# First statistics of all tiles made in the fill, both norms on ScalarE, row lengths as a product of two powers

**Profile.** The page is one execution under the profiler, slowest core; times in us unless marked ns, Lnnn a source line. Parts: engine busy times, 40 slices in busy tenths (PEclk is TensorE's granted clock), DMA queues, the critical chain, the costliest instruction groups (busy, mean ns, idle before and its releaser), DMA issues.

```text
span 654.8 us, 20781 instructions
## 1 busy us (share of the span) xinstructions
PE 505.5 (77%) x7377; PEld 416.6 (64%) x7377; DVE 463.4 (71%) x1400; ACT 297.0 (45%) x789; POOL 327.5 (50%) x335
## 2 busy tenths in 40 slices
PE   2448897787877787768842639999989989899990
PEld 1325665565655555556631339999989989898560
DVE  5555679999999999997645526766565575654497
ACT  3214555456656545564432305554645455454310
POOL 5000011555565555545475633777777777777300
PEclk9667889799999999998785779999999999899995
DMA  8889888646766454540000014544444544531395
GB/s 294 266 231 271 261 264 239 175 131 190 195 193 199 121 134 114 127 135 21 22 19 7 9 53 126 155 128 126 121 136 149 165 130 144 158 112 34 134 350 168
DMA packets 80681, 98.32 MB, mean 150 GB/s; under 512 B 12081, under 2 KB 58959, under 8 KB 80480
## 3 DMA queue, kind: packets, MB, share of 16 engines
q1 hardware_dynamic: 66544, 82.92, 42.8%
q0 software_dynamic: 9216, 12.02, 6.0%
q10 hardware_dynamic: 4848, 2.40, 1.3%
HBM read 50.00 MB, written 54.30 MB: 159 GB/s over the span
## 4 chain that ended last, share of the span: by engine, by line
PE 36%; DVE 8%; issue 5%; POOL 4%; DMA 2%; ACT 1%; POOLq 0%; DVEq 0%; ACTq 0%
PE banks L941 16%; PE banks L967 10%; POOL expert_slots L429 3%; PE banks L952 3%; DMA pair_results<-yout,yidx 2%; PE banks L914 2%; PE banks L917 2%; PE banks L924 1%; DVE x_all L1270 1%; DVE mx L1014 1%; DVE rload L1264 1%; PE banks L758 1%; PE banks L849 1%; ACT yout L664 1%; DMA xg<-expert_slots 0%
## 5 line engine op out<-in xcount | busy, mean ns | idle before, releaser
L511 POOL DMA_INDIRECT pair_results<-yout,yidx x160 | 162.1, 1013 | 68.5 <-issue 36.9
L429 POOL DMA_INDIRECT expert_slots<-xfe,sidx x128 | 126.1, 985 | 120.4 <-DVE mx L1014 50.6
L941 PE MATMUL banks<-xgT_parts,wgu_parts 128*128 128x320 f32 x768 | 133.3, 322 | 5.9 <-DVE hact L1278 5.3
L941 PEld LDWEIGHTS banks<-xgT_parts,wgu_parts 128*128 128x128 f32 x768 | 115.2, 192 | 9.2 <-DVE hact L1278 7.3
L548 ACT ACTIVATE pt<-banks 128x512 f32<-128x512 f32 x128 | 69.5, 596 | 80.9 <-PE banks L739 80.6
L1014 DVE TENSOR_REDUCE mx<-banks 128x8 f32<-128x1024 f32 x64 | 78.0, 1219 | 25.5 <-PE banks L708 25.5
L1278 DVE TENSOR_TENSOR hact<-hact,banks 128x320 f32<-128x320 f32 x128 | 56.9, 480 | 54.7 <-ACT hact L645 53.5
L664 ACT ACTIVATE yout<-banks,ypair 128x128 f32<-128x128 f32 x160 | 44.9, 372 | 76.2 <-PE banks L967 71.5
L967 PE MATMUL banks<-wdn,hact 128*128 128x128 f32 x640 | 76.6, 275 | 1.2 <-DVE hact L1278 1.2
L967 PEld LDWEIGHTS banks<-wdn,hact 128*128 128x128 f32 x640 | 75.0, 192 | 1.4 <-issue 1.4
L645 ACT ACTIVATE hact<-banks 128x320 f32<-128x320 f32 x128 | 53.7, 452 | 44.0 <-PE banks L941 42.6
(11 more groups left out here) (144 smaller groups left out, 912.7 us busy)
## 6 DMA issues: line engine op xcount, KB each, us to landing
expert_slots<-fill SPq DMA_DIRECT2D x32, 325.0 KB, 6.5
xg<-expert_slots SPq DMA_DIRECT2D x32, 325.0 KB
pair_results<-zero SPq DMA_DIRECT2D x32, 256.0 KB
rload<-pair_results SPq DMA_DIRECT2D x16, 512.0 KB, 5.5
kS<-rotated_keys SPq DMA_DIRECT2D x32, 240.0 KB
qS<-rotated_queries SPq DMA_DIRECT2D x32, 192.0 KB
wgu<-in_L_ffn_wg_dram SPq DMA_DIRECT2D x32, 128.0 KB
wgu<-in_L_ffn_wu_dram SPq DMA_DIRECT2D x32, 128.0 KB
```

Source lines behind the costliest of these rows:

```text
L429: g.indirect_dma_start(out=slots_d, out_offset=bass.IndirectOffsetOnAxis(ap=sidx[:, m % NB, j, k:k + 1], axis=0), in_=xfe[:, m % NB, j, k, ...
L511: g.indirect_dma_start(out=pairs_d, out_offset=bass.IndirectOffsetOnAxis(ap=yidx[:, c, j:j + 1], axis=0), in_=yout[:, c, j, :], in_offset= ...
L941: last = mm(bank[2 + 2 * w + h][:, 0:CH], wgu_parts[:, e.b, wp, w, h * P:(h + 1) * P], xgT_parts[:, e.b, xp, ch * CH:(ch + 1) * CH], start ...
```

**Timings so far.**

| what | value |
|---|---|
| time, median of 3 (lowest, highest) | 654.47 us (653.07, 655.56) |
| profiled execution: time, span | 656.58 us, 654.8 us |
| TensorE busy | 505.5 us (77%) |
| VectorE busy | 463.4 us (71%) |
| ScalarE busy | 297.0 us (45%) |
| GpSimd busy | 327.5 us (50%) |

**Task.**

```python
def _layernorm(x, axis=-1, eps=1e-05):
    m = jnp.mean(x, axis=axis, keepdims=True)
    v = jnp.var(x, axis=axis, keepdims=True)
    return (x - m) / jnp.sqrt(v + eps)
...
    qkv = x @ Wqkv                       # x: 4 x 1024 x 128 float32; 16 heads of 8
    ...
    q, k = _apply_rope(q, k)
    ...
    allowed = (dist <= 0) & (dist >= -(w - 1))          # w = 64
    scores = jnp.einsum('bhqd,bhkd->bhqk', q, k) / jnp.sqrt(jnp.float32(d))
    scores = jnp.where(allowed[None, None], scores, -jnp.inf)
    weights = jax.nn.softmax(scores, axis=-1)
    out = jnp.einsum('bhqk,bhkd->bhqd', weights, v)
    return out @ Wout
...
    shared = jax.nn.silu(xf @ sg) * (xf @ su) @ sd
    xn = _l2norm(xf)
    group_scores = xn @ _l2norm(group_centroids).T      # 8 groups, 4 chosen
    expert_scores = xn @ _l2norm(expert_centroids).T + bias   # 32 experts
    ...
    top_scores, top_idx = jax.lax.top_k(masked, K)      # K = 4
    gates = jax.nn.softmax(top_scores, axis=-1)
    capacity = max(1, int(N / E * K * CAP_FACTOR))      # 640
    ...
    h = jax.nn.silu(jnp.einsum('ecd,edh->ech', buf, wg)) * jnp.einsum('ecd,edh->ech', buf, wu)
    out_e = jnp.einsum('ech,ehd->ecd', h, wd)
    ...
    return (shared + routed).reshape(b, s, d)
...
    x = x + _L0_attn_ref(_layernorm(x, axis=-1), L0_attn_Wqkv, L0_attn_Wout)
    x = x + _L0_ffn_ref(_layernorm(x, axis=-1), L0_ffn_group_centroids, L0_ffn_expert_centroids,
                      L0_ffn_bias, L0_ffn_wg, L0_ffn_wu, L0_ffn_wd, L0_ffn_sg, L0_ffn_su, L0_ffn_sd)
```

**Change tried.** The mean and variance of the first norm, which each step made for the pair that enters, are made in six groups of tiles: tiles 0 to 3 at the start, the other 28 in the first three steps. GpSimd raises the variances to -1/2 by groups. Both norms, x times a scale plus an offset, are applied by ScalarE instead of VectorE, the second one straight to all four copies of a row. Row lengths, before a reciprocal and three more operations on VectorE, come as powers from GpSimd, two of which are multiplied. The last quarter of the weighted values of a pair moves to the next step, and the normalisation behind the choice of slots. The input is loaded in three pieces; the slots are filled in three parts, spread over more steps; the pair results are zeroed behind the last step's transfers. VectorE's rearranging of the weights moves to the front and the clearing of the key strips to GpSimd.

```diff
+    GROUPS = ((0, 2), (2, 4), (4, 12), (12, 20), (20, 28), (28, 32))
+    def group_of(n):
+        return [g for g, (first, last) in enumerate(GROUPS) if first <= 2 * n < last][0]
...
     NB = 3
-    NZERO = NT
-    NFILL = NE
+    NZERO = 8
+    FILL_ROWS = (0, 52, 103, P)
+    NFILL = 4
...
+            sp.dma_start(x_all[:, 4:12, :], x_v[:, 4:12, :]).then_inc(S.x_next, 16)
             sp.dma_start(tabs[:, :, :], const[:, TAB:TAB + 2 * T].rearrange("p (w t) -> p w t", w=2))\
               .then_inc(S.tab_loaded, 16)
             sp.wait_ge(S.wqkv_loaded, 16)
-            sp.dma_start(x_all[:, 4:NT, :], x_v[:, 4:NT, :]).then_inc(S.x_loaded, 16)
+            sp.dma_start(x_all[:, 12:NT, :], x_v[:, 12:NT, :]).then_inc(S.x_loaded, 16)
...
-            def zero_pairs(ts):
-                for t in ts:
-                    sp.dma_start(pairs_v[t], zero[:, :]).then_inc(S.zeroed, 16)
-            def fill_slots(es):
-                for e in es:
-                    sp.dma_start(slots_v[e], fill[:, :, :].rearrange("p j c -> p (j c)")).then_inc(S.filled, 16)
+            def zero_pairs():
+                per = NT // NZERO
+                for i in range(NZERO):
+                    sp.dma_start(pairs_d.rearrange("(p t k) d -> p t (k d)", p=P, k=TOPK)[:, i * per:(i + 1) * per],
+                                 zero[:, :].unsqueeze(1).broadcast_to([P, per, TOPK * D])).then_inc(S.zeroed, 16)
+            def fill_slots(part, first, last):
+                per = NE // NFILL
+                lo, hi = FILL_ROWS[part:part + 2]
+                for i in range(first, last):
+                    sp.dma_start(slots_v[i * per:(i + 1) * per, lo:hi].rearrange("e p c -> p e c"),
+                                 fill[lo:hi, :, :].rearrange("p j c -> p (j c)").unsqueeze(1)
+                                 .broadcast_to([hi - lo, per, ST * ROW])).then_inc(filled[part], 16)
...
-            fill_slots(range(0, 8))
+            fill_slots(0, 0, 2)
...
-                if m < 3:
-                    fill_slots(range(8 * (m + 1), 8 * (m + 2)))
-                if 3 <= m < 11:
-                    if m == 3:
-                        sp.wait_ge(S.zero_done, 1)
-                    zero_pairs(range(4 * (m - 3), 4 * (m - 2)))
+                if m < 2:
+                    fill_slots(0, 2 + m, 3 + m)
+                elif m < 2 * len(FILL_ROWS) - 2:
+                    fill_slots(m // 2, m % 2 * 2, m % 2 * 2 + 2)
...
+            sp.wait_ge(S.zero_done, 1)
+            zero_pairs()
...
+            g.memset(powers[:, 0], -0.5).then_inc(S.powers_set, 1)
+            g.memset(powers[:, 1], 0.5).then_inc(S.powers_set, 1)
+            g.memset(powers[:, 2], -0.5).then_inc(S.powers_set, 1)
...
+            def first_power(group):
+                first, last = GROUPS[group]
+                pool.wait_ge(S.ve1_ready, group + 1)
+                pool.wait_ge(S.cent_len, 1)
+                g.tensor_tensor(pn[:, first:last], ve1[:, first:last], mhalf[:, 0:last - first], ALU.pow).then_inc(S.n_pow, 1)
+            first_power(0)
+            first_power(1)
...
+            g.memset(kS[:, :, :, :].rearrange("p x g t -> p (x g t)").bitcast(F32), 0.0).then_inc(S.strip_fill, 1)
...
+                    wait(pool, S.xf_ready, 2 * (w - 1))
+                    wait(pool, S.unit_ready, w - 1)
+                    g.tensor_tensor(pout[:, w % 2], pin[:, :, :], powers[:, :, :], ALU.pow).then_inc(S.w_pow, 1)
...
+                def values_out(m, j):
+                    if m is not None:
+                        act.wait_ge(S.pv_done, 2 * m + (j + 1))
+                        wait(act, S.pvT_done, 2 * m - 1 + j)
                         a.copy(pvT[:, j], bank[6][:, :]).then_inc(S.pv_evac, 1)
                 def middle():
                     if f is not None:
                         act.wait_ge(S.split_rest, f + 1)
                         a.copy(parts[:, f % 2, 1, :, WIN:], r1[:, :, :]).then_inc(S.split_mid, 1)
+                values_out(w, 1)
                 if f is not None:
                     act.wait_ge(S.xnT_done, f + 1)
                     a.copy(xT_all[:, WIN + f * PW:WIN + (f + 1) * PW], bank[5][:, 0:PW]).then_inc(S.xnT_evac, 1)
+                if n is not None:
+                    act.wait_ge(S.off1_ready, group_of(n) + 1)
+                    wait(act, S.xnT_done, n)
+                    for t in (2 * n, 2 * n + 1):
+                        a.activation(xn[:, t % 2], x_all[:, t, :], ACT.Identity, bias=off1[:, t:t + 1], scale=pn[:, t:t + 1])\
+                         .then_inc(S.xn_ready, 1)
                 exponentials(0, 0)
+                if r is not None:
+                    act.wait_ge(S.off2_ready, r + 1)
+                    wait(act, dispatched[r % NB], 16 * 2 * TOPK * (r // NB))
+                    for j in range(2):
+                        a.activation(xfe[:, r % NB, j, :, 0:D], x_all[:, 2 * r + j:2 * r + j + 1, :].broadcast_to([P, TOPK, D]),
+                                     ACT.Identity, bias=off2[:, j:j + 1], scale=pout[:, r % 2, 0, j:j + 1])\
+                         .then_inc(S.xf_ready, 1)
                 if z is not None:
                     act.wait_ge(S.route, 16 * z + 15)
                     wait(act, S.gate_done, 2 * z)
...
                 if s is None:
                     middle()
                 if r is not None:
-                    act.wait_ge(S.xf_ready, 2 * r + 2)
-                    for j in range(2):
-                        a.copy(xfe[:, r % NB, j, 1:TOPK, 0:D],
-                               xfe[:, r % NB, j, 0:1, 0:D].broadcast_to([P, TOPK - 1, D])).then_inc(S.xf_copied, 1)
...
-                values_out(0)
+                values_out(s, 0)
...
-                values_out(1)
...
+                    weighted_values(w, 1, 1)
+                if f is not None and s is not None:
+                    norm_turned()
+                if s is not None:
+                    second_scores(0, 0)
...
-                if f is not None and s is not None:
-                    norm_turned()
-                if s is not None:
-                    second_scores(0, 0)
...
-                    weighted_values(1, 0)
-                    weighted_values(1, 1)
+                    weighted_values(s, 1, 0)
...
+            dve.wait_ge(S.wqkv_loaded, 16)
+            for w in range(2):
...
+            def statistics(first, last):
+                for t in range(first, last):
+                    v.bn_stats(st1[:, t], x_all[:, t, :]).then_inc(S.st1_done, 1)
+                for t in range(first, last):
+                    dve.wait_ge(S.st1_done, t + 1)
+                    hold(dve)
+                    v.bn_aggr(mv1[:, t], st1[:, t]).then_inc(S.mv1_done, 1)
+            def variances(group):
+                first, last = GROUPS[group]
+                dve.wait_ge(S.mv1_done, last)
+                v.tensor_scalar(ve1[:, first:last], mv1[:, first:last, 1], EPS, None, ALU.add).then_inc(S.ve1_ready, 1)
+            def offsets(group):
+                first, last = GROUPS[group]
+                dve.wait_ge(S.n_pow, group + 1)
+                v.scalar_tensor_tensor(off1[:, first:last], mv1[:, first:last, 0], -1.0, pn[:, first:last], ALU.mult, ALU.mult)\
+                 .then_inc(S.off1_ready, 1)
             dve.wait_ge(S.x_first, 16)
+            for g in range(2):
+                statistics(*GROUPS[g])
+                variances(g)
+            for g in range(2):
+                offsets(g)
             def step(n, f, p, s, w, r, z):
                 row = lambda t: x_all[:, t, :]
                 by_group = lambda ap: ap.rearrange("p j (g e) -> p j g e", g=NGR)
                 by_head = lambda bk: bk[:, :].rearrange("p (h d) -> p h d", h=H)
-                def first_stats():
-                    if n == 2:
-                        dve.wait_ge(S.x_loaded, 16)
-                    for j in range(2):
-                        v.bn_stats(st1[:, j], row(2 * n + j)).then_inc(S.ln1, 1)
-                    for j in range(2):
-                        dve.wait_ge(S.ln1, 5 * n + 1 + j)
-                        hold(dve)
-                        v.bn_aggr(mv1[:, n % 2, j], st1[:, j]).then_inc(S.ln1, 1)
-                    dve.wait_ge(S.ln1, 5 * n + 4)
-                    wait(dve, S.n_pow, n)
-                    v.tensor_scalar(ve1[:, :], mv1[:, n % 2, :, 1], EPS, None, ALU.add).then_inc(S.ln1, 1)
-                def first_norm():
-                    dve.wait_ge(S.n_pow, n + 1)
-                    wait(dve, S.xnT_done, n)
-                    for j in range(2):
-                        v.tensor_scalar(xn[:, j], row(2 * n + j), mv1[:, n % 2, j, 0:1], pn[:, n % 2, j:j + 1],
-                                        ALU.subtract, ALU.mult).then_inc(S.xn_ready, 1)
...
+                        dve.wait_ge(S.x_next, 16)
+                    if f == 1:
+                        dve.wait_ge(S.x_loaded, 16)
+                    group = GROUPS[f + 2] if f < 3 else None
+                    if group:
```

(165 more changed lines are left out.)

**Effect.** New time over old: 1.0466, so slower.

| kernel | median us (lowest to highest) | ratio to before, 95% interval |
|---|---|---|
| before | 653.33 (649.76 to 655.56) | |
| changed | 683.42 (680.58 to 687.90) | 1.0466 (1.0435 to 1.0496) |

A forecast was written before the change was run, and what follows sets the result against it. VectorE was taken to bound the attention stage. From 654.5 us, 20 off for the steady steps, 2 off for relieved DMA and 1 added for the drain gave 633.5; predicted 633 us, 620 to 645 eight times in ten.

The forecast's parts named there:

- Spreading the fill and putting the zeroing behind the steps relieves DMA: From 60 to 92 us, DMA at a share of 0.86 is relieved by the spread fill and later zeroing: 2 us gained.
- VectorE bounds the steady stage: Attention stage, VectorE busy 30.07 of 32 us: 2.0 us less per pair, about 12 pairs, 24 us at most, 20 taken.
- TensorE comes next but gives way: Attention stage: TensorE, 14.5 us of work per step, is next; part of its 1.2 and 1.0 us waits goes too.
- ScalarE takes about 0.9 us more per step: Attention stage: ScalarE gets about 0.9 us more work per step, which it has room for.
- The statistics of 28 tiles go mostly into idle time: First 92 us: 12 us of statistics fall mostly into idle time of VectorE, busy 21.65 of 32 us from 60 to 92.
- The drain loses 1 us: Drain: a wider power and the extra hop to ScalarE cost about 1 us.
- The way to a slower kernel that was named: Fill of the pipeline: 12 us of statistics on its chain leave 4 us of steady gain, about 662 us; slower 0.03.

**Why the prediction was wrong.**

The main cause of the outcome: the new fill of the expert slots. It was cut in parts of 52, 51 and 25 rows of 128, and behind the 51-row transfers the mean share of the DMA engines was 0.21 at 77 GB/s from 66 to 81 us, where the kernel before had 0.83 and 260 GB/s. The strips of keys and queries that every step sends through HBM were issued behind them, and TensorE waited 56 us for them, while from 81 to 94 us no compute engine worked. With 52 rows instead of 51 in the second part the kernel took 645.87 instead of 683.42 us; with the old fill put back, and all else of the change kept, 631.80; the old kernel with the new fill alone took 708.25, in a single run, against 653.55.

The share is what 3 of 16 engines would give (0.19), and 51 is 3 x 17. The Trainium skill, DMA: Bandwidth & Descriptors, section "Why a DMA increments its semaphore by 16 and not by 1", states that a transfer goes to the largest number of engines up to 16 that divides the outer size of both its sides. By that, as an estimate, 51 rows go to 3 engines and 52 to 13; the trace agrees, with a share of 0.21 at 51 rows and of 0.62 and 0.73 in the same stretches with parts of 52 and 24 rows, and with three packets of the fill under way at once for 25.3 of 30.5 us at 51 rows, most often 13 at 52 and 16 at 128. Which engines carried them the trace does not name.

Step by step:

- "Spreading the fill and putting the zeroing behind the steps relieves DMA: 2 us gained." This is the step that failed. The fill was judged by the mean DMA share, 0.86, as if any transfer used all engines. What replaced the 2 us gained was 51.6 us lost, 683.42 against 631.80 with the old fill. That the number of rows per transfer changed from 128 to 52, 51 and 25 stood in the diff and was passed over. Nor did the spreading relieve anything with row counts that are multiples of 16: with parts of 64, 48 and 16 rows the kernel took 644.19 us, 12.4 more than with the old fill; why is open. The zeroing behind the steps was not tried by itself.
- VectorE bounds the steady stage, the change takes 2.0 us per pair off it, and 20 of at most 24 us are realised. The mechanism was right, the total too small. VectorE's maxima of the scores mark the steps: with the old fill put back the time from those of the 7th pair to those of the 16th fell from 164.7 to 147.9 us, 1.9 us for each of nine steps, and VectorE was still busy 30.49 of 32 us. But the six steps from the first maxima to those of the 7th pair gained another 10.5 us (103.8 to 93.3), so 27.3 in all, over the 24 held to be most.
- TensorE comes next but gives way, since the last weighted values move a step later and the places ahead of the normalisation. Right with the old fill: TensorE's waits for the exponentials fell from 11.7 to 0.7 us between 92 and 284 us, and from 220 to 252 us it is busy 28.23 of 32 us, before 25.43.
- ScalarE takes about 0.9 us more per step. Too small, without effect: two first norms of 0.49 us and two second norms of 0.81 in place of two copies of 0.51 are 1.6 us, and ScalarE's whole busy time rose from 297.0 to 319.2 us, 1.4 per pair. The Trainium skill, ScalarE: Activation LUTs, section "What ACT_TABLE_LOAD costs", gives an operation of N columns 186 + 0.833 N ns and some 93 ns more for each scale or bias read from a tile: 479 and 798 ns for 128 and 512 columns, an estimate with which the 493 and 808 ns of the trace agree.
- The statistics of 28 tiles go mostly into idle time. Right: of 12 us at most 3.4 show, by which the first maxima come later with the old fill in place (41.4 against 38.0 us). That the statistics are what delays them was not tried by itself.
- The drain loses 1 us. Right with the old fill: 336.8 to 337.7 us from the last maxima to the end, the experts included. The way to a slower kernel that was named, the statistics on the chain that fills the pipeline, is not what happened.

With the old fill in place the kernel took 631.80 us, close to the 633 forecast, but partly by luck: the steps gave 27.3 us instead of 20, the first maxima came 3.4 us later, for which the sum had no term, and the new fill, which was to help to 2 us, is not in that kernel.

**What to carry to other kernels.**

When a diff changes the outer size of a DMA, count the engines it can use before its bytes: here 52 rows instead of 51 raised the rate from 76 GB/s to 163 and 213. What a slow background transfer cost here was the wait for what was issued behind it, the step's own strips. A side change that comes along with the main one (here a fill cut in parts beside statistics moved off the busiest engine) wants its own term in the sum, with its own row.

**What the runs showed of the hardware.**

- One row of 128 decided over 37.6 us: behind transfers of 51 rows the DMA share was 0.21 at 75 to 77 GB/s, in two kernels with different work around them, and three packets of the fill were under way at once.
- A slow transfer holds back the issuing queue too: behind two fills of 51 rows SyncE took 15.05 us to issue a write that took 0.55 us in the kernel before.
- TensorE's clock fell with the stall: through the 13 us without work (81 to 94 us) and the 10 us behind them the granted clock was 0.50, the level of 1.2 GHz, after 0.92 in the stretch ahead of them; from 104 to 119 us it was 0.93 again.
